# One VectorE instruction for the maxima of both banks of a sequence, and one for the shift of the second sequence

## The chip, the cores and the metric

One Trainium2 chip, all 8 cores. Every core runs the same program on its own 2 of the 16 sequences and holds a full copy of the weights; the cores exchange nothing. The metric is the device time of the slowest core in microseconds (us). It is 95.53 us for the kernel before, the median of 2 runs (95.44 and 95.62).

## The reference, cut to what matters

`x` and `ctx` are 16 sequences of 64 tokens with 128 features, in fp32. Nine layers follow each other: self attention, cross attention, MLP (`sa0`, `ca0`, `ff0`), cross attention, MLP (`ca1`, `ff1`), cross attention whose result replaces the ten tokens of highest score in each sequence (`ca2`), self attention, cross attention (`sa3`, `ca3`) and a mixture of 8 experts (`moe`). Each of the six attentions has 16 heads of width 8 and computes, per head,

```python
s = einsum('blhd,bmhd->bhlm', q, k)          # causal mask in sa0 only
p = softmax(s)                                # exp(s - max over keys) / sum
a = einsum('bhlm,bmhd->blhd', p, v)
```

The change lies in `s - max over keys`.

## The kernel before, in words

The instructions of every engine are written out by hand, in the order in which that engine runs them; semaphores order them between engines and, where one instruction of an engine reads what another one wrote, within an engine. Nothing is planned by a program. The layers run one after another, each on the whole of the core's 128 tokens, so nearly every step waits for the one before it.

An attention has its scores in PSUM tile `ps_s`, four banks of 512 fp32 columns: banks 0 and 1 for the first sequence, banks 2 and 3 for the second. A bank holds, in its first 256 columns, 4 slots of 64 keys; a slot is one head in the upper and one in the lower 64 partitions. The steps from the scores to the heads' outputs are:

1. TensorE, L803: 16 matmuls fill the four banks in order; the last of each bank raises `scores_ready`.
2. VectorE, `shift` (L530 to L545): for the first sequence a maximum per row and slot of bank 0, the same of bank 1 (L539, 128x256 into 128x4 each), then the subtraction for bank 0 alone (L545, 128x256). Then two maxima and two subtractions for banks 2 and 3. A subtraction waits for `row_max_ready` of its bank.
3. ScalarE, L393 to L397: bank 1 (`ACT_BANK`) is shifted here instead, in four instructions of 64 columns with the negated maximum as bias. They start when the maximum of bank 1 is ready. The tile `shifted` in SBUF takes what both engines write.
4. TensorE, L815 to L826: per bank, in the order 0, 1, 2, 3, a wait for that bank's shift and two transposes (L825) into the bank's other 256 columns.
5. ScalarE, L401 to L404: per bank the exponential of the transposed scores into `probs_t`, once `scores_turned` is raised.
6. TensorE, L830 to L842: per sequence a wait for both banks' exponentials (`probs_ready`), then 16 matmuls that sum the probabilities (`den_ready`) and 16 for the values (`o_ready`). They stand behind the transposes of all four banks in TensorE's order.
7. VectorE, `normalize` (L547 to L555): a reciprocal per sequence (L551), then a product per sequence (L555, `heads_out`). TensorE's output projection (L850) waits for these.

In `sa0` VectorE makes keys for `ca0` between steps 2 and 7, in `ca0` it takes statistics of the context there, and in `ca2` it finishes the token ranking (L608 to L611). In `ca2` ScalarE copies `x` (L369) between steps 3 and 5. The functions `keep_warm` (L663) issue small matmuls on zeros where TensorE would otherwise be idle.

Of the kernel before, what the change touches and what calls it, by code (L numbers as in the profile page):

```python
# [15 lines left out]
ALU = mybir.AluOpType  # L16
ACT = mybir.ActivationFunctionType
AX_X = mybir.AxisListType.X
# [4 lines left out]
P = 128  # L23
D = 128
SEQS, SEQ = 16, 64
SEQS_CORE = SEQS // CORES
HEADS, HD = 16, 8
STRIPS, HALVES, PAIRS, EVENS = 2, 2, 2, 2
SLOTS = PAIRS * EVENS
# [11 lines left out]
ACT_BANK = 1  # L41
# [78 lines left out]
def build(nc, x_in, ctx_in, weights, mlp_w, moe_w1, moe_w2, router_w, cols, rows, identity, tables, out):  # L120
    with ExitStack() as ctx:
        def sb(name, shape, dt=F32):
            return ctx.enter_context(nc.sbuf_tensor(name, shape, dt))

        def sem(name):
            return ctx.enter_context(nc.semaphore(name))
# [33 lines left out]
        row_max = sb("row_max", [P, SEQS_CORE * STRIPS, SLOTS])  # L160
        shifted = sb("shifted", [P, SEQS_CORE * STRIPS, SLOTS * SEQ])
# [24 lines left out]
        ps_s = ctx.enter_context(nc.psum_tensor("ps_s", [P, SEQS_CORE * STRIPS, 512], F32))  # L186
# [28 lines left out]
        scores_ready, row_max_ready, shift_done = sem("scores_ready"), sem("row_max_ready"), sem("shift_done")  # L215
# [140 lines left out]
        def _(act):  # L356
# [9 lines left out]
            def copy_x(n):  # L366

                act.wait_ge(y_ready, n + 1)
                nc.scalar.copy(x_sb[:, :], ps_y[:, 0:D]).then_inc(x_copied, 1)  # L369
# [20 lines left out]
            def attention(name):  # L390

                a = ATTNS.index(name)
                act.wait_ge(row_max_ready, SEQS_CORE * STRIPS * a + ACT_BANK + 1)  # L393
                for t in range(SLOTS):
                    keys_t = slice(t * SEQ, (t + 1) * SEQ)
                    ins = nc.scalar.activation(shifted[:, ACT_BANK, keys_t], ps_s[:, ACT_BANK, keys_t], ACT.Identity, bias=row_max[:, ACT_BANK, t:t + 1])  # L396
                ins.then_inc(act_shift_done, 1)  # L397
                if name == "ca2":
                    copy_x(LAYER["ff1"])

                for b in range(SEQS_CORE * STRIPS):  # L401
                    act.wait_ge(scores_turned, SEQS_CORE * STRIPS * a + b + 1)
                    turned = ps_s[:, b, SLOTS * SEQ:2 * SLOTS * SEQ].rearrange("p (j q) -> p j q", j=PAIRS)
                    nc.scalar.activation(probs_t[:, b], turned, ACT.Exp, scale=SCALE).then_inc(probs_ready, 1)  # L404
# [10 lines left out]
            act.wait_ge(ctx_turned, 1)  # L415
            nc.scalar.copy(feat["ctx"][:, :], ps_s[:, 0, 0:P]).then_inc(ctx_copied, 1)
            attention("sa0")

            place_values("ca0", ps_s[:, 0])
            attention("ca0")  # L420
            load_functions(ACT.Gelu_apprx_tanh, 1)

# [8 lines left out]
            place_values("ca1", ps_s[:, 0])  # L431
            load_functions(ACT.Exp, 2)
            attention("ca1")
            load_functions(ACT.Silu, 3)

# [29 lines left out]
        def _(dve):  # L465
            v = nc.vector
# [63 lines left out]
            def shift(name):  # L530


                a = ATTNS.index(name)
                for s in range(SEQS_CORE):
                    banks = range(s * STRIPS, (s + 1) * STRIPS)
                    scores = [ps_s[:, b, 0:SLOTS * SEQ].rearrange("p (t k) -> p t k", t=SLOTS) for b in banks]
                    for b in banks:
                        dve.wait_ge(scores_ready, SEQS_CORE * STRIPS * a + b + 1)
                        v.tensor_reduce(row_max[:, b], scores[b % STRIPS], AX_X, ALU.max, negate=(b == ACT_BANK)).then_inc(row_max_ready, 1)  # L539
                    for b in banks:  # L540
                        if b == ACT_BANK:
                            continue
                        dve.wait_ge(row_max_ready, SEQS_CORE * STRIPS * a + b + 1)
                        most = row_max[:, b].rearrange("p (t k) -> p t k", k=1).broadcast_to([P, SLOTS, SEQ])
                        v.tensor_tensor(shifted[:, b].rearrange("p (t k) -> p t k", t=SLOTS), scores[b % STRIPS], most, ALU.subtract).then_inc(shift_done, 1)  # L545

            def normalize(name):  # L547
                a = ATTNS.index(name)
# [16 lines left out]
            rope_keys("sa0")  # L565
            place_queries("sa0")
            shift("sa0")
            rope_keys("ca0")
            normalize("sa0")

            norm(LAYER["ca0"])
            place_queries("ca0")
            shift("ca0")

            dve.wait_ge(ctx_loaded, 16)
# [9 lines left out]
            norm(LAYER["ca1"])  # L585
            place_queries("ca1")
            shift("ca1")
            normalize("ca1")

# [12 lines left out]
            scores = ps_h[:, 2 * P:2 * P + SEQ]  # L602
# [57 lines left out]
        def _(pe):  # L660
            mm = nc.tensor.matmul

            def keep_warm(layer, wait, bank):  # L663


                for _ in range(WARM[layer].get(wait, 0)):
                    mm(bank[0:BLOCK_F, 0:WARM_N], zeros16[:, :].broadcast_to([P, BLOCK_F]), zeros16[:, :].broadcast_to([P, WARM_N]), start=True, stop=True)  # L667
# [71 lines left out]
            def attention(name):  # L739
                a, n = ATTNS.index(name), LAYER[name]  # L740
                b = LAYERS[n]
# [73 lines left out]
                for s in range(SEQS_CORE):  # L815
                    for g in range(STRIPS):
                        bank = s * STRIPS + g
                        keep_warm(name, f"shift{s}{g}", spare_in)
                        if bank == ACT_BANK:
                            pe.wait_ge(act_shift_done, a + 1)  # L820
                        else:
                            pe.wait_ge(shift_done, (SEQS_CORE * STRIPS - 1) * a + bank + (bank < ACT_BANK))
                        for j in range(PAIRS):
                            at = SLOTS * SEQ + j * BLOCK
                            ins = nc.tensor.transpose(ps_s[:, bank, at:at + HALVES * SEQ], shifted[:, bank, j * BLOCK:(j + 1) * BLOCK], ident[:, :])  # L825
                        ins.then_inc(scores_turned, 1)  # L826
# [96 lines left out]
            for b in LAYERS:  # L923
                if b["kind"] == "attn":
                    attention(b["name"])
                elif b["kind"] == "mlp":
                    mlp(b["name"])
                else:
                    experts()
# [127 lines left out]
```

## Time and profile before

| what | value |
|---|---|
| median of 2 runs | 95.53 us |
| the profiled execution's own time | 95.04 us |
| its span, slowest core (core 3) | 93.2 us |
| spans of the eight cores | 90.9 to 93.2 us |
| busy TensorE, VectorE, ScalarE | 84%, 49%, 47% of the span |
| L539, 24 instructions on VectorE | 9.0 us busy |
| L545, 18 instructions on VectorE | 6.9 us busy |
| L825, 48 transposes on TensorE | 9.7 us busy |

The span runs from a core's first to its last instruction; the device time has 1.84 us around it. An instruction's duration runs from its start to its end, and instructions of one engine overlap, so that they follow each other faster than their durations say. In the timeline a run of instructions of one form is merged: the first number is the start of the first, the second the time from there to the end of the last, and `xN` their count. The bracket gives the idle time before it and what ended that. `PEld` is TensorE's load of a stationary operand, `PE` its matmuls.

### The profile page before, as it was taken

To read this page: it belongs to the slowest core of one execution; us is meant where nothing else is said; L and a number is where in the kernel's file an instruction comes from. 1 tells how busy PE (TensorE), PEld (TensorE's weight loads), DVE (VectorE), ACT (ScalarE), POOL (GpSimd) and SP (SyncE) were. 2 spreads that over 40 slices of the span, in tenths; PEclk is the share of its full clock that TensorE was granted. 3 is DMA by queue.
4 is the path that set the end of the run, shared out by engine and by line. 5 is a ranking of instruction groups with operands and counts; after the bars stand their busy time and mean duration, and the time that the engine had idled before them with its cause. 6 is when DMAs were issued, how large, how long until landed. Compare 5 with 4: busy or idle time off the path is not lost.

```text
span 93.2 us, 2341 instructions; the slowest of 8 cores (90.9 to 93.2 us)
## 1 busy us (share of the span) xinstructions
PE 78.5 (84%) x947; PEld 59.8 (64%) x947; DVE 46.0 (49%) x156; ACT 44.1 (47%) x130; POOL 9.6 (10%) x20
## 2 busy tenths in 40 slices
PE   6979699975698967999898987599659879999990
PEld 4639457752376943968764855268326679999980
DVE  1326369635965054751278754964396517312211
ACT  0500336200788584693809002544159147888760
POOL 7501402300022020000001020002000200000000
PEclk9999999999999998599999999999999999999999
DMA  1899999999971000000000000000000000000000
GB/s 54 95 272 286 242 315 380 361 316 309 327 274 49 0 4 7 0 0 0 0 7 0 0 0 0 7 0 0 0 7 0 0 4 7 0 0 0 0 0 28
DMA packets 2890, 7.81 MB, mean 84 GB/s; under 512 B 576, under 2 KB 1600, under 8 KB 2624
## 3 DMA queue, kind: packets, MB, share of 16 engines
q1 hardware_dynamic: 2448, 7.50, 26.6%
q10 hardware_dynamic: 432, 0.17, 0.8%
q8 instruction: 7, 0.11, 0.5%
q14 instruction: 3, 0.02, 0.1%
HBM read 7.60 MB, written 0.07 MB: 82 GB/s over the span
## 4 chain that ended last, share of the span: by engine, by line
PE 60%; issue 14%; DVE 10%; ACT 5%; DMA 5%; POOL 1%; POOLq 1%; SPq 0%; DVEq 0%
PE ps_s L893 8%; PE ps_s L825 7%; PE ps_s L839 6%; DMA w_sb<-in_weights 5%; PE ps_s L803 4%; ACT shifted L396 4%; PE ps_q L910 4%; PE ps_k L910 4%; PE ps_y L850 3%; DVE row_max L539 3%; PE ps_q L714 3%; PE ps_y L679 2%; DVE feat_self L496 2%; PE ps_s L871 2%; PE ps_y L885 2%
## 5 line engine op out<-in xcount | busy, mean ns | idle before, releaser
L454 ACT ACTIVATE hid_e<-ps_s,cols_sb 128x128 f32<-128x128 f32 x32 | 11.4, 368 | 5.9 <-PE ps_s L893 4.1
L396 ACT ACTIVATE shifted<-ps_s,row_max 128x64 f32<-128x64 f32 x24 | 5.6, 315 | 15.4 <-DVE row_max L539 15.4
L825 PE MATMUL ps_s<-ident,shifted 128*128 128x128 f32 x48 | 9.7, 320 | 3.4 <-DVE shifted L545 2.2
L893 PE MATMUL ps_s<-feat_self,moe_sb 128*128 128x128 f32 x64 | 12.0, 277 | 0.5 <-DVE feat_self L496 0.5
L539 DVE TENSOR_REDUCE row_max<-ps_s 128x4 f32<-128x256 f32 x24 | 9.0, 415 | 5.6 <-PE ps_s L803 5.6
L825 PEld LDWEIGHTS ps_s<-ident,shifted 128*128 128x128 f32 x48 | 5.7, 155 | 7.8 <-DVE shifted L545 5.0
L893 PEld LDWEIGHTS ps_s<-feat_self,moe_sb 128*128 128x128 f32 x64 | 9.5, 192 | 0.7 <-DVE feat_self L496 0.7
L404 ACT ACTIVATE probs_t<-ps_s 128x256 f32<-128x256 f32 x24 | 8.9, 386 | 1.8 <-PE ps_s L825 1.6
L551 DVE RECIPROCAL rden<-ps_s 128x64 f32<-128x64 f32 x12 | 6.6, 558 | 4.4 <-PE ps_s L839 4.4
L364 ACT ACT_TABLE_LOAD x6 | 7.7, 1283 | 2.2 <-issue 2.1
L667 PE MATMUL ps_s<-zeros 128*32 128x256 bf16 x39 | 7.4, 352 | 1.5 <-POOL zeros L319 0.9
L803 PE MATMUL ps_s<-keys,queries 32*64 32x256 f32 x96 | 6.9, 401 | 2.0 <-DVE queries L528 1.1
L386 ACT COPY values<-ps_h 64x128 f32<-64x128 f32 x4 | 1.0, 260 | 12.5 <-PE ps_h L727 12.5
L545 DVE TENSOR_TENSOR shifted<-ps_s,row_max 128x256 f32<-128x256 f32 x18 | 6.9, 412 | 0.0
L327 POOL TENSOR_TENSOR rstd<-moments,minus_half 128x1 f32<-128x1 f32 x7 | 3.8, 549 | 29.7 <-DVE moments L486 29.7
L667 PEld LDWEIGHTS ps_s<-zeros 128*32 128x32 bf16 x39 | 4.3, 120 | 3.5 <-DMA w_sb<-in_weights 0.9
L910 PE MATMUL ps_q<-moe_sb,hid_e 128*128 128x128 f32 x32 | 6.3, 278 | 0.0
L910 PE MATMUL ps_k<-moe_sb,hid_e 128*128 128x128 f32 x32 | 5.8, 277 | 0.0
L803 PEld LDWEIGHTS ps_s<-keys,queries 32*64 32x64 f32 x96 | 3.1, 131 | 3.8 <-DVE queries L528 1.7
L496 DVE TENSOR_SCALAR feat_self<-ps_h,cols_sb 128x128 f32<-128x128 f32 x7 | 2.9, 410 | 4.7 <-PE ps_h L693 3.2
L839 PE MATMUL ps_s<-probs_t,tables_sb 128*32 128x64 f32 x192 | 5.2, 225 | 0.0
L714 PE MATMUL ps_q<-feat_self,w_sb 128*128 128x128 f32 x16 | 3.6, 335 | 1.8 <-DVE feat_self L496 1.5
(138 smaller groups left out, 130.7 us busy)
## 6 DMA issues: line engine op xcount, KB each, us to landing
moe_sb<-in_moe_w SPq DMA_DIRECT2D x2, 2048.0 KB, 17.2
w_sb<-in_weights SPq DMA_DIRECT2D x5, 256.0 KB, 9.7
mlp_sb<-in_mlp_w SPq DMA_DIRECT2D x2, 512.0 KB, 9.0
w_sb<-in_weights SPq DMA_DIRECT2D x1, 384.0 KB, 6.2
w_sb<-in_weights SPq DMA_DIRECT2D x1, 128.0 KB, 5.5
tables_sb<-in_tables SPq DMA_DIRECT2D x1, 120.0 KB, 5.4
tables_sb<-in_tables SPq DMA_DIRECT2D x1, 99.0 KB, 5.2
ident<-in_identity ACTq DMA_DIRECT2D x1, 64.0 KB, 2.5
```

The source lines that it names most:

```text
L364: nc.scalar.activation(act_junk[0:1, i:i + 1], ones_row[:, 0:1], func)
L396: ins = nc.scalar.activation(shifted[:, ACT_BANK, keys_t], ps_s[:, ACT_BANK, keys_t], ACT.Identity, bias=row_max[:, ACT_BANK, t:t + 1])
L404: nc.scalar.activation(probs_t[:, b], turned, ACT.Exp, scale=SCALE).then_inc(probs_ready, 1)
L454: nc.scalar.activation(hid_e[:, e % 2, c, :], ps_s[:, c, 0:P], ACT.Gelu, bias=col("moe", f"f{e}_{c}")).then_inc(expert_active, 1)
L539: v.tensor_reduce(row_max[:, b], scores[b % STRIPS], AX_X, ALU.max, negate=(b == ACT_BANK)).then_inc(row_max_ready, 1)
L545: v.tensor_tensor(shifted[:, b].rearrange("p (t k) -> p t k", t=SLOTS), scores[b % STRIPS], most, ALU.subtract).then_inc(shift_done, 1)
L667: mm(bank[0:BLOCK_F, 0:WARM_N], zeros16[:, :].broadcast_to([P, BLOCK_F]), zeros16[:, :].broadcast_to([P, WARM_N]), start=True, stop=True)
L803: ins = mm(dst, queries[f, s], keys[f, a, s].rearrange("p t k -> p (t k)"), start=not b.get("causal"), stop=True)
L825: ins = nc.tensor.transpose(ps_s[:, bank, at:at + HALVES * SEQ], shifted[:, bank, j * BLOCK:(j + 1) * BLOCK], ident[:, :])
L839: ins = mm(ps_s[k * BLOCK_F:(k + 1) * BLOCK_F, s * STRIPS + (what is not None), 0:SEQ], cells[:, h * HALF_F:h * HALF_F + BLOCK_F], probs_t ...
L893: mm(ps_s[:, c, 0:P], moe1_sb[:, e, c * P:(c + 1) * P], feat["self"][:, :], start=True, stop=True).then_inc(expert_hidden, 1)
L910: ins = mm(ps_e[e % 2][:, 0:D], hid_e[:, e % 2, c, :], moe2_sb[:, e, c, :], start=(c == 0), stop=(c == CH - 1))
```

## The change

The two maxima of a sequence become one instruction over both banks (128x512 into 128x8), always negated. It waits for both banks' scores. For the first sequence the shift of bank 0 stays one instruction of 256 columns, now an addition of the negated maximum. For the second sequence the two subtractions become one addition over both banks (128x512). Per attention VectorE issues 4 instructions instead of 7. `row_max_ready` now counts sequences, ScalarE waits for the first sequence's, and `shift_done` rises once per sequence: TensorE's transposes of banks 2 and 3 both wait for the one addition. Nothing else is touched.

```diff
@@ ScalarE, attention
-                act.wait_ge(row_max_ready, SEQS_CORE * STRIPS * a + ACT_BANK + 1)
+                act.wait_ge(row_max_ready, SEQS_CORE * a + 1)
@@ VectorE, shift
                 for s in range(SEQS_CORE):
-                    banks = range(s * STRIPS, (s + 1) * STRIPS)
-                    scores = [ps_s[:, b, 0:SLOTS * SEQ].rearrange("p (t k) -> p t k", t=SLOTS) for b in banks]
-                    for b in banks:
-                        dve.wait_ge(scores_ready, SEQS_CORE * STRIPS * a + b + 1)
-                        v.tensor_reduce(row_max[:, b], scores[b % STRIPS], AX_X, ALU.max, negate=(b == ACT_BANK)).then_inc(row_max_ready, 1)
-                    for b in banks:
-                        if b == ACT_BANK:
-                            continue
-                        dve.wait_ge(row_max_ready, SEQS_CORE * STRIPS * a + b + 1)
-                        most = row_max[:, b].rearrange("p (t k) -> p t k", k=1).broadcast_to([P, SLOTS, SEQ])
-                        v.tensor_tensor(shifted[:, b].rearrange("p (t k) -> p t k", t=SLOTS), scores[b % STRIPS], most, ALU.subtract).then_inc(shift_done, 1)
+                    banks = slice(s * STRIPS, (s + 1) * STRIPS)
+                    scores = ps_s[:, banks, 0:SLOTS * SEQ].rearrange("p b (t k) -> p b t k", t=SLOTS)
+                    dve.wait_ge(scores_ready, SEQS_CORE * STRIPS * a + (s + 1) * STRIPS)
+                    v.tensor_reduce(row_max[:, banks], scores, AX_X, ALU.max, negate=True).then_inc(row_max_ready, 1)
+                    dve.wait_ge(row_max_ready, SEQS_CORE * a + s + 1)
+                    if s == 0:
+                        most = row_max[:, 0].rearrange("p (t k) -> p t k", k=1).broadcast_to([P, SLOTS, SEQ])
+                        v.tensor_tensor(shifted[:, 0].rearrange("p (t k) -> p t k", t=SLOTS), scores[:, 0], most, ALU.add).then_inc(shift_done, 1)
+                    else:
+                        most = row_max[:, banks].rearrange("p b (t k) -> p b t k", k=1).broadcast_to([P, STRIPS, SLOTS, SEQ])
+                        v.tensor_tensor(shifted[:, banks].rearrange("p b (t k) -> p b t k", t=SLOTS), scores, most, ALU.add).then_inc(shift_done, 1)
@@ TensorE, attention
                         else:
-                            pe.wait_ge(shift_done, (SEQS_CORE * STRIPS - 1) * a + bank + (bank < ACT_BANK))
+                            pe.wait_ge(shift_done, SEQS_CORE * a + s + 1)
```

## Rows read from the trace of the kernel before

**Rows 1.** The page, its first line
```profile
span 93.2 us, 2341 instructions; the slowest of 8 cores (90.9 to 93.2 us)
```

**Rows 2.** Span and mean granted TensorE clock by core
```profile
core 0: 91.0 us, clock 1.000
...
core 3: 93.2 us, clock 0.982
```

**Rows 3.** Chain that ended last, sa3: start us, us, what
```profile
59.09 0.94 ACT shifted L396 x4
...
60.07 1.13 PE ps_s L825 x6
```

**Rows 4.** Timeline of ca3, core 3: start, us, engine, line
```profile
67.77 0.76 DVE L539 TENSOR_REDUCE row_max<-ps_s 128x4 f32<-128x256 f32 x2 [0.75 <-PE ps_s L803]
68.45 0.41 DVE L545 TENSOR_TENSOR shifted<-ps_s,row_max 128x256 f32<-128x256 f32 x1
68.56 0.93 ACT L396 ACTIVATE shifted<-ps_s,row_max 128x64 f32<-128x64 f32 x4 [2.86 <-DVE row_max L539]
...
68.92 0.44 PE L825 MATMUL ps_s<-ident,shifted 128*128 128x128 f32 x2 [0.75 <-DVE shifted L545]
...
69.44 0.74 DVE L545 TENSOR_TENSOR shifted<-ps_s,row_max 128x256 f32<-128x256 f32 x2
...
69.55 1.13 PE L825 MATMUL ps_s<-ident,shifted 128*128 128x128 f32 x6 [0.19 <-ACT shifted L396]
...
70.02 1.08 ACT L404 ACTIVATE probs_t<-ps_s 128x256 f32<-128x256 f32 x3 [0.25 <-PE ps_s L825]
70.61 0.27 PEld L839 LDWEIGHTS ps_s<-probs_t,tables_sb 128*32 128x32 f32 x16 [0.17 <-issue]
...
71.10 1.10 DVE L551 RECIPROCAL rden<-ps_s 128x64 f32<-128x64 f32 x2 [0.92 <-PE ps_s L839]
...
71.15 0.27 PEld L839 LDWEIGHTS ps_s<-probs_t,tables_sb 128*32 128x32 f32 x16
...
72.12 0.34 DVE L555 TENSOR_TENSOR heads_out<-ps_s,rden 128x64 f32<-128x64 f32 x2
```

**Rows 5.** The same timeline in short windows, which split the merged runs
```profile
67.08 0.66 PE L803 MATMUL ps_s<-keys,queries 32*64 32x256 f32 x8 [0.38 <-DVE queries L528]
...
69.77 0.41 DVE L545 TENSOR_TENSOR shifted<-ps_s,row_max 128x256 f32<-128x256 f32 x1
...
70.24 0.20 PEld L825 LDWEIGHTS ps_s<-ident,shifted 128*128 128x128 f32 x2
...
70.71 0.39 ACT L404 ACTIVATE probs_t<-ps_s 128x256 f32<-128x256 f32 x1
```

**Rows 6.** VectorE's groups by line: busy us, mean ns, idle before
```profile
L520 DVE TENSOR_TENSOR keys<-ps_k,tables_sb 128x512 f32<-128x512 f32 x1 | 0.7, 691 | 0.6 <-PE ps_k L714 0.6
```

**Rows 7.** Timeline of ca0, two VectorE instructions, the second reads the first's result
```profile
21.41 0.28 DVE L506 TENSOR_TENSOR rope_q<-ps_q,tables_sb 128x128 f32<-128x128 f32 x1
21.72 0.29 DVE L507 TENSOR_TENSOR queries<-rope_q 128x128 f32<-128x128 f32 x1
```

**Rows 8.** Chain that ended last, a pair of TensorE matmuls in the experts
```profile
77.26 0.22 PE ps_s L893 x2
```

**Rows 9.** Timeline of ca2, ScalarE
```profile
49.69 0.28 ACT L369 COPY x_sb<-ps_y 128x128 f32<-128x128 f32 x1
...
49.83 1.59 ACT L404 ACTIVATE probs_t<-ps_s 128x256 f32<-128x256 f32 x4
```

**Rows 10.** ca1 on core 3: a window's busy us by engine, PEclk, DMA; three timeline rows
```profile
36.00:40.00 4.00, 4.00 (x28) 3.01 (x28) 2.41 (x7) 1.84 (x7) 0.00 (x0) 0.58 0.02 4
...
36.67 0.75 DVE L539 TENSOR_REDUCE row_max<-ps_s 128x4 f32<-128x256 f32 x2 [0.75 <-PE ps_s L803]
...
38.33 1.88 PE L825 MATMUL ps_s<-ident,shifted 128*128 128x128 f32 x8
...
41.65 0.34 DVE L555 TENSOR_TENSOR heads_out<-ps_s,rden 128x64 f32<-128x64 f32 x2
```

## The prediction

> **What bounds the kernel now.** I read the page first, then spans and clocks by core, the chain of waits, VectorE's groups by line, and last the timeline of one attention in short windows. The page's span is that of core 3 [rows 1]; its clock mean of 0.982 against 1.000 on core 0 [rows 2] says that part of it ran at the lower of TensorE's two clocks. No engine is busy all the time, and no loop repeats a steady state: the kernel is one chain of dependent steps, so a step costs what it delays the next engine by. In the chain the stretch from the scores to the transposes goes through VectorE, then ScalarE's shift of bank 1, then six transposes [rows 3]. But the chain hides a tie there, and the timeline of ca3 shows it [rows 4, 5]. VectorE does its seven instructions without a pause, from 67.77 to 70.18 (the last subtraction starts at 69.77 and lasts 0.41). The load for bank 3's transposes starts at 70.24, 0.06 after that end. So bank 3, the last, is paced by VectorE's last subtraction, not by ScalarE and not by TensorE. Behind it hang two things: TensorE starts the first sequence's sums at 70.61, 0.37 after bank 3's load, because they stand behind all transposes; and bank 3's exponential starts at 70.71, 0.47 after the same load, and ends at 71.10, when the second sequence's sums start (71.15). The two reciprocals take these up at 71.10 and just behind each other, and heads_out follows at 72.12. What the change does to this stretch it does six times, once per attention.
>
> **First maximum.** It now needs both banks. The first reduction starts at 67.77, when eight matmuls, two banks' worth, have ended (67.08 + 0.66 = 67.74) [rows 4, 5]. So bank 1 is there almost at once: between 0 and 0.33 us later (its own reduction followed at queue distance without idle time), and I take 0.06. No row has a maximum over 512 columns. The subtraction and the maximum of 256 columns take the same 0.41 us, and a product of 512 columns from PSUM takes 0.69 [rows 6]. I take 0.69 for both new wide forms; twice the queue distance of 0.33 (0.66) and twice 0.41 (0.82) bound it. The maxima are there at 67.83 + 0.69 = 68.52. The old pair ended at 67.77 + 0.76 = 68.53. ScalarE's shift of bank 1 therefore starts at 68.56 as before: nothing gained or lost.
>
> **Shift of bank 0.** Before, the subtraction started at 68.45 without waiting, since its maximum was long ready. Now the addition reads what the instruction ahead of it wrote. The price of such a wait is 0.03 us from end to start (21.69 to 21.72) [rows 7], where independent instructions overlap by 0.41 - 0.33 = 0.08. It runs 68.55 to 68.96, 0.10 later. Bank 0's transposes slip from 68.92 to 69.02 and end near 69.46, still before bank 1's start at 69.55 [rows 4]: hidden, with 0.09 to spare; beyond that each 0.1 would be 0.1 on bank 1.
>
> **Second sequence.** The maximum starts one queue distance behind the addition, 68.55 + 0.33 = 68.88, and ends at 69.57. The addition over both banks waits for it, 69.60, and ends at 70.29. Before, bank 2 was ready at 69.85 and bank 3 at 70.18. So three instructions fewer do not shorten the queue: the three overlaps of 0.08 and small fixed costs that are saved go into two exposed waits and the late start, and the end slips by 0.11.
>
> **What is late next.** Bank 2's transposes used to run under bank 3's subtraction. Now both banks are released at 70.29: bank 2 loads at 70.35, bank 3 a pair behind it. A pair of full-rate fp32 matmuls is 0.22 us long in the chain [rows 8]; I take that as the distance (in the stretch at half clock it is 0.43, see below). Bank 3 loads at 70.57 instead of 70.24: 0.33 later. The first sequence's sums start at 70.94 instead of 70.61, also 0.33 later. The exponential of bank 2 starts at 70.35 + 0.47 = 70.82. Bank 3's could start at 71.04, but must follow bank 2's on ScalarE. A copy of 128 columns is followed 0.14 after its start by the next instruction [rows 9]; for 256 columns I take 0.27, between 0.14 and the 0.35 of the three exponentials of rows 4, which wait for transposes. So it starts at 71.09 and ends at 71.48 instead of 71.10: 0.38 later. The second reciprocal and both heads_out follow that. In sa0, ca0 and ca2 VectorE's other work between shift and reciprocals slips by 0.11, less than the reciprocals' 0.33, and stays hidden.
>
> **The sum.** 0.11 (VectorE's end) + 0.22 (bank 3 behind bank 2) + 0.05 (exponentials) = 0.38 us per attention, six times 2.3 us. The span goes from 93.2 to 95.5, the profiled execution from 95.04 to 97.3. That execution was 0.49 under the median of the runs; on the median the forecast is 95.53 + 2.3 = 97.8 us, slower by 2.4%.
>
> **A rule weighed against this.** The Trainium skill, "VectorE: DVE Perf Modes", section "The TRN2 errata — SBUF-src ops pay a fixed extra latency per instruction", says that the fixed part is paid per instruction and advises tiles of 512 elements or more. It gives (N + 151)/0.96 ns for an fp32 tensor_tensor, 691 ns at 512, which is what rows 6 show. By that rule alone the change would gain; its case is the first rival.
>
> **Rivals.**
> *The shorter queue wins; not slower.* From 256 to 512 columns an instruction grows by 0.69 - 0.41 = 0.28, of a queue distance of 0.33, so 0.05 per instruction is fixed, and three fewer save 0.16. If the additions didn't expose the waits, following at 0.61 instead of 0.72, VectorE would end at 67.83 + 0.61 + 0.33 + 0.61 + 0.69 = 70.07, 0.11 earlier than now. Then 0.22 - 0.11 + 0.05 = 0.16 per attention, six times 1.0: 96.5 us, within 2%. It decides only if the end comes before 69.91 (70.18 - 0.27), where nothing is left of the loss. Against it: rows 7 show the wait. Chance 0.08.
> *More stretches at the lower clock.* TensorE idles 0.3 us longer per attention before bank 2. On core 3 the window of 36 to 40 has a granted clock of 0.58, part of it at 1.2 GHz; the attention in it takes from 36.67 to 41.99, 5.32 us, where ca3 takes 67.77 to 72.46, 4.69 [rows 4, 10]. One more such stretch on the slowest core adds 0.63: 98.4 us; two, 99.1. For it: the clock of core 3 fell just in an attention, while core 0, with the same program, had none such [rows 2], so little decides it. Against it: the fillers and all other idle gaps stay. Chance 0.13.
> *The lower clock hides a part.* In that same stretch the eight transposes run back to back, 1.88 us for 8, 0.43 per bank, and VectorE is not their pace [rows 10]. There the change costs perhaps 0.1 instead of 0.38. If the slowest core has such a stretch in a shift again, the sum is 5 x 0.38 + 0.1 = 2.0: 97.5 us. Chance 0.09.
> *No effect on the end,* since something not shown paces the sums: 95.5 us, chance 0.03; and a real gain of over 2% (under 93.6), for which I see no mechanism, 0.02. The forecast itself has 0.65.
>
> **Range and chances.** The forecast's own range is 97.3 to 98.3: the exponentials' distance moves it by -0.3 to +0.5 over six attentions, 0.66 instead of 0.69 for three wide instructions by -0.5, and the pair distance and the 0.06 by a few tenths; 0.82 for three would give 99.9 and is far from rows 6. With the rivals on either side the range is 97.0 to 98.8. A change of 2%, about what a measurement of this kernel can tell from no change, is 97.44. Slower by more: most of the forecast (0.61), the clock (0.13) and over half of the hidden part (0.05), 0.79. Within 2%: the rest of these, the shorter queue and no effect, 0.19. Faster 0.02.
>
> **What would show it.** In ca3 of the changed kernel: one reduction of about 0.69 us starting 0.06 after the place of the old one; ScalarE's shift of bank 1 at the same distance as now (0.79 after the first scores are taken up); an addition over 128x512 that starts some 0.03 after the second reduction ends and ends 2.5 us after the first reduction's old start (now 2.41); four transposes in one run behind it; two exponentials some 0.27 apart; and heads_out 4.73 after the reduction's start, against 4.35. Wrong would be: a wide form that takes 0.8 or 0.5 us; bank 1's scores coming 0.2 later; an idle time on ScalarE before bank 3's exponential; or a clock that is lower on more cores than now.

## The result, and the profile of the changed kernel

The changed kernel takes 98.3 us (median of 12 runs) against 95.37 us for the kernel before (median of 10, 94.57 to 95.93); the ratio is 1.025, 95% interval 1.018 to 1.032. Measured once more beside other kernels it was 98.43 against 94.87 us, ratio 1.036, 1.032 to 1.040. The ratios are taken from the executions in which neither die was in its slower state, the medians from all; so the first pair of medians gives 1.031 and not 1.025. Both intervals lie above 1: slower, by 2.5 to 3.6%. Only the second lies wholly above 2%, and why the two differ by a per cent isn't shown. Forecast were 97.8 us and 2.4%, range 97.0 to 98.8.

Spans and mean granted TensorE clock by core, changed kernel; they answer to [rows 2]:

```profile
core 3: 93.7 us, clock 1.000
...
core 5: 93.4 us, clock 1.000
core 6: 96.5 us, clock 0.965
```

Two cores kept the full clock throughout. They took 93.4 and 93.7 us, where core 0 took 91.0 before [rows 2]: 2.4 to 2.7 us more with no clock in it. What precedes the first scores is a part of these spans, and differs from core to core. Without it, the difference can be read from the first reduction of all to the end of ca3's heads_out, on core 0 before and on core 3 of the changed kernel:

```profile
10.75 0.76 DVE L539 TENSOR_REDUCE row_max<-ps_s 128x4 f32<-128x256 f32 x2 [1.50 <-PE ps_s L803]
...
69.84 0.34 DVE L555 TENSOR_TENSOR heads_out<-ps_s,rden 128x64 f32<-128x64 f32 x2
```
```profile
10.94 0.69 DVE L538 TENSOR_REDUCE row_max<-ps_s 128x8 f32<-128x512 f32 x1 [1.56 <-PE ps_s L803]
```

Before it is 70.18 - 10.75 = 59.43 us. In the changed kernel, whose first reduction stands 0.06 later in its attention, it is 72.83 - 10.94 + 0.06 = 61.95: 2.52 more. On the same two cores each of five attentions grows from 4.69 to 5.09 us, and ca0 to 5.20. So the chain is read on core 3. Its timeline of ca3, which answers to [rows 4]:

```profile
67.80 0.69 DVE L538 TENSOR_REDUCE row_max<-ps_s 128x8 f32<-128x512 f32 x1 [0.81 <-PE ps_s L803]
68.53 0.93 ACT L396 ACTIVATE shifted<-ps_s,row_max 128x64 f32<-128x64 f32 x4 [2.86 <-DVE row_max L538]
68.53 0.42 DVE L542 TENSOR_TENSOR shifted<-ps_s,row_max 128x256 f32<-128x256 f32 x1
68.87 0.68 DVE L538 TENSOR_REDUCE row_max<-ps_s 128x8 f32<-128x512 f32 x1
69.00 0.20 PEld L825 LDWEIGHTS ps_s<-ident,shifted 128*128 128x128 f32 x2 [1.32 <-DVE shifted L542]
...
69.51 0.20 PEld L825 LDWEIGHTS ps_s<-ident,shifted 128*128 128x128 f32 x2 [0.30 <-ACT shifted L396]
69.58 0.69 DVE L545 TENSOR_TENSOR shifted<-ps_s,row_max 128x512 f32<-128x512 f32 x1
70.33 0.42 PEld L825 LDWEIGHTS ps_s<-ident,shifted 128*128 128x128 f32 x4 [0.62 <-DVE shifted L545]
70.33 0.66 PE L825 MATMUL ps_s<-ident,shifted 128*128 128x128 f32 x4 [0.39 <-DVE shifted L545]
70.80 0.66 ACT L404 ACTIVATE probs_t<-ps_s 128x256 f32<-128x256 f32 x2 [0.44 <-PE ps_s L825]
70.91 0.27 PEld L839 LDWEIGHTS ps_s<-probs_t,tables_sb 128*32 128x32 f32 x16 [0.17 <-issue]
...
71.41 1.16 DVE L551 RECIPROCAL rden<-ps_s 128x64 f32<-128x64 f32 x2 [1.14 <-PE ps_s L839]
...
71.52 0.27 PEld L839 LDWEIGHTS ps_s<-probs_t,tables_sb 128*32 128x32 f32 x16
...
72.49 0.34 DVE L555 TENSOR_TENSOR heads_out<-ps_s,rden 128x64 f32<-128x64 f32 x2
```

The reader sees each step of the forecast here.

- VectorE waits 0.81 us before the first reduction instead of 0.75 [rows 4]: bank 1's scores come 0.06 later.
- Each wide form lasts 0.68 to 0.69.
- The addition of bank 0 starts 0.04 after the end of the maximum that it reads (67.80 + 0.69 = 68.49, 68.53).
- ScalarE's shift of bank 1 starts at the same place as before, 0.73 after a reduction that starts 0.06 later, together 0.79.
- All four transposes of banks 2 and 3 are one run of 0.66. Two alone take 0.44 [rows 4], so the second bank is 0.22 behind the first.

One short window of ScalarE gives the start of bank 3's exponential:

```profile
71.08 0.38 ACT L404 ACTIVATE probs_t<-ps_s 128x256 f32<-128x256 f32 x1
```

It is 0.28 behind bank 2's (70.80). From the first reduction to the end of heads_out it is 72.83 - 67.80 = 5.03, plus 0.06 for the later start, 5.09 us; before, 72.46 - 67.77 = 4.69 [rows 4]. The attention lost 0.40 us, forecast 0.38.

VectorE's groups on core 3, which answer to [rows 6]:

```profile
L538 DVE TENSOR_REDUCE row_max<-ps_s 128x8 f32<-128x512 f32 x12 | 8.2, 686 | 5.2 <-PE ps_s L803 5.2
...
L545 DVE TENSOR_TENSOR shifted<-ps_s,row_max 128x512 f32<-128x512 f32 x6 | 4.1, 691 | 0.2
...
L542 DVE TENSOR_TENSOR shifted<-ps_s,row_max 128x256 f32<-128x256 f32 x6 | 2.5, 424 | 0.2
```

VectorE's busy time for these steps falls, from 9.0 + 6.9 = 15.9 us to 14.8, and the kernel gets slower: busy time of an engine that works in bursts says nothing of when its last result is there.

### The profile page after: what moved, and what is told of

Read it like the earlier page. It is cut to its first block, busy times and chain, and to the rows that moved or that the text cites. A ratio compares the mean times of both kernels' runs of the same rounds, so it can differ in the third digit from the quotient of the medians.

```text
span 96.5 us, 2323 instructions; the slowest of 8 cores (93.2 to 96.5 us)
## 1 busy us (share of the span) xinstructions
PE 80.3 (83%) x947; PEld 60.8 (63%) x947; DVE 46.0 (48%) x138; ACT 44.2 (46%) x130; POOL 9.6 (10%) x20
## 4 chain that ended last, share of the span: by engine, by line
PE 58%; DVE 18%; issue 15%; DMA 3%; POOL 2%; ACT 1%; POOLq 1%; DVEq 0%
PE ps_s L893 8%; PE ps_s L839 6%; DVE row_max L538 5%; PE ps_s L803 5%; PE ps_s L825 4%; PE ps_q L910 4%; PE ps_k L910 4%; PE ps_y L850 3%; DMA x_sb<-in_x 3%; DVE shifted L545 3%; PE ps_q L714 3%; PE ps_y L679 2%; DVE feat_self L496 2%; PE ps_s L871 2%; PE ps_k L714 2%
## 5 line engine op out<-in xcount | busy, mean ns | idle before, releaser
L396 ACT ACTIVATE shifted<-ps_s,row_max 128x64 f32<-128x64 f32 x24 | 5.6, 314 | 15.9 <-DVE row_max L538 15.9
L538 DVE TENSOR_REDUCE row_max<-ps_s 128x8 f32<-128x512 f32 x12 | 8.2, 686 | 6.6 <-PE ps_s L803 6.6
L803 PE MATMUL ps_s<-keys,queries 32*64 32x256 f32 x96 | 7.4, 429 | 2.0 <-DVE queries L528 1.1
L839 PE MATMUL ps_s<-probs_t,values 128*32 128x64 f32 x192 | 5.1, 227 | 0.0
L376 ACT ACTIVATE keys<-ps_k,tables_sb 128x128 f32<-128x128 f32 x12 | 3.4, 370 | 3.3 <-PE ps_k L714 3.3
```

The source lines that it names most:

```text
L538: v.tensor_reduce(row_max[:, banks], scores, AX_X, ALU.max, negate=True).then_inc(row_max_ready, 1)
L803: ins = mm(dst, queries[f, s], keys[f, a, s].rearrange("p t k -> p (t k)"), start=not b.get("causal"), stop=True)
L839: ins = mm(ps_s[k * BLOCK_F:(k + 1) * BLOCK_F, s * STRIPS + (what is not None), 0:SEQ], cells[:, h * HALF_F:h * HALF_F + BLOCK_F], probs_t ...
```

## The experiments

The yardstick is ca3 on a core at full clock: from the first reduction's start to the end of heads_out, plus 0.06 where the first reduction is wide. (The expectations count from the first scores instead, 0.03 earlier: their 5.12 is the 5.09 here, and their 4.87 is 4.84.)

**One half of the change: the maxima.** Its edit to the changed kernel, with a signal per bank again:

```diff
+                    for b in range(s * STRIPS, (s + 1) * STRIPS):
+                        if b == ACT_BANK:
+                            continue
+                        most = row_max[:, b].rearrange("p (t k) -> p t k", k=1).broadcast_to([P, SLOTS, SEQ])
+                        v.tensor_tensor(shifted[:, b].rearrange("p (t k) -> p t k", t=SLOTS), scores[:, b % STRIPS], most, ALU.add).then_inc(shift_done, 1)
```

> One part of the change alone: the maxima of a sequence are one instruction, the shifts of banks 2 and 3 stay one instruction each with a signal each. Theory (the loss is mostly that bank 3's transposes fall behind bank 2's): VectorE's stretch ends 2.57 us after the first reduction's start against 2.41 before, no pair of transposes is queued, so about 0.16 us per attention, 1.0 us in all, ratio 1.010. Rival (the wide maxima and the waits behind them are the loss): as much as the whole change, about 0.40 us per attention, ratio 1.025.

VectorE's timeline of ca3, core 3:

```profile
66.69 0.69 DVE L538 TENSOR_REDUCE row_max<-ps_s 128x8 f32<-128x512 f32 x1 [0.81 <-PE ps_s L802]
...
68.47 0.76 DVE L544 TENSOR_TENSOR shifted<-ps_s,row_max 128x256 f32<-128x256 f32 x2
...
71.16 0.34 DVE L554 TENSOR_TENSOR heads_out<-ps_s,rden 128x64 f32<-128x64 f32 x2
```

71.50 - 66.69 + 0.06 = 4.87, 0.18 more than before (expected 0.16). The ratio is 1.016, 1.008 to 1.025; the 1.010 expected lies inside, near the lower end. The last addition ends 2.54 + 0.06 = 2.60 after the old place of the first reduction, against 2.41 before: all of the 0.18 is VectorE's own lateness, and nothing is queued behind it. The rival, that the maxima are the whole loss, falls.

**The other half: the addition.** Its edit to the kernel before:

```diff
+                    else:
+                        dve.wait_ge(row_max_ready, SEQS_CORE * STRIPS * (a + 1))
+                        most = row_max[:, both].rearrange("p b (t k) -> p b t k", k=1).broadcast_to([P, STRIPS, SLOTS, SEQ])
+                        v.tensor_tensor(shifted[:, both].rearrange("p b (t k) -> p b t k", t=SLOTS), scores, most, ALU.add).then_inc(shift_done, 1)
```

> The other part alone: maxima per bank as before, one addition over banks 2 and 3, one signal for both. Theory: the addition ends 2.47 us after the first reduction's start (0.06 later than the last subtraction before), then 0.22 for bank 3 behind bank 2 and 0.05 on ScalarE: 0.33 us per attention, 2.0 us in all, ratio 1.021. Rival (the maxima are the loss): 0.06 us per attention at most, ratio 1.000 to 1.004.

VectorE's timeline of ca3, core 1:

```profile
67.66 0.76 DVE L540 TENSOR_REDUCE row_max<-ps_s 128x4 f32<-128x256 f32 x2 [0.75 <-PE ps_s L806]
...
69.44 0.69 DVE L548 TENSOR_TENSOR shifted<-ps_s,row_max 128x512 f32<-128x512 f32 x1
...
72.35 0.34 DVE L558 TENSOR_TENSOR heads_out<-ps_s,rden 128x64 f32<-128x64 f32 x2
```

72.69 - 67.66 = 5.03, 0.34 more (expected 0.33); ratio 1.028, 1.008 to 1.048. The addition ends 2.47 after the first reduction's start, 0.06 later than before, so 0.28 of the 0.34 lies behind VectorE. The halves add up to 0.52, more than the 0.40 of both together: the lateness of VectorE is 0.18 and 0.06 apart, but 0.12 together, since behind the wide maxima the wide addition (0.69) ends 0.07 earlier than two narrow ones (0.76).

**The release alone.** The kernel before with one edit on TensorE, and no instruction of VectorE changed:

```diff
-                            pe.wait_ge(shift_done, (SEQS_CORE * STRIPS - 1) * a + bank + (bank < ACT_BANK))
+                            pe.wait_ge(shift_done, (SEQS_CORE * STRIPS - 1) * a + (1 if s == 0 else SEQS_CORE * STRIPS - 1))
```

> The kernel before with one edit on TensorE: the transposes of bank 2 wait for the last subtraction too, as those of bank 3 do. No instruction of VectorE changes. Theory: the distance of the two banks' transposes costs 0.22 us and the exponentials 0.05, so 0.27 us per attention, 1.6 us in all, ratio 1.017. Rival (TensorE and ScalarE have slack there, VectorE alone sets the loss): no change, ratio 1.000.

VectorE and TensorE in ca3, core 3:

```profile
67.55 0.76 DVE L539 TENSOR_REDUCE row_max<-ps_s 128x4 f32<-128x256 f32 x2 [0.75 <-PE ps_s L803]
...
69.21 0.75 DVE L545 TENSOR_TENSOR shifted<-ps_s,row_max 128x256 f32<-128x256 f32 x2
...
72.17 0.34 DVE L555 TENSOR_TENSOR heads_out<-ps_s,rden 128x64 f32<-128x64 f32 x2
```
```profile
70.01 0.65 PE L825 MATMUL ps_s<-ident,shifted 128*128 128x128 f32 x4 [0.25 <-DVE shifted L545]
```

72.51 - 67.55 = 4.96, 0.27 more, as expected. VectorE ends where it ended before (2.41), and the same run of four transposes as in the changed kernel appears. The median of four was 97.43 us (95.70 to 97.74) against 95.31; four so far apart don't settle a ratio, and this experiment rests on the timeline. With it the changed kernel's 0.40 is split: 0.27 to 0.28 from the two banks that are released together, shown by this run, which changes nothing else, and 0.12 from VectorE's end, read in the changed kernel's timeline. TensorE and ScalarE have no slack there.

**The waits alone.** The changed kernel with the same four instructions in the order maximum, maximum, addition, addition:

```diff
                     v.tensor_reduce(row_max[:, banks], scores(s), AX_X, ALU.max, negate=True).then_inc(row_max_ready, 1)
+                for s in range(SEQS_CORE):
+                    banks = slice(s * STRIPS, (s + 1) * STRIPS)
                     dve.wait_ge(row_max_ready, SEQS_CORE * a + s + 1)
```

> The changed kernel with both wide maxima ahead of both additions, so that no addition stands right behind the maximum that it reads. Theory: VectorE's stretch gets shorter by the two exposed waits, the end comes 2.28 us after the first reduction's start, 0.13 before that of the kernel before; 0.22 for the pair and 0.05 on ScalarE remain, so 0.14 us per attention, 0.8 us in all, ratio 1.009. Rival (the waits cost nothing, a wide form costs as much as two narrow ones): no shorter than the changed kernel, ratio 1.025.

VectorE's timeline of ca3, core 3:

```profile
66.98 1.29 DVE L539 TENSOR_REDUCE row_max<-ps_s 128x8 f32<-128x512 f32 x2 [0.81 <-PE ps_s L806]
68.18 0.42 DVE L545 TENSOR_TENSOR shifted<-ps_s,row_max 128x256 f32<-128x256 f32 x1
68.51 0.68 DVE L548 TENSOR_TENSOR shifted<-ps_s,row_max 128x512 f32<-128x512 f32 x1
...
71.41 0.34 DVE L558 TENSOR_TENSOR heads_out<-ps_s,rden 128x64 f32<-128x64 f32 x2
```

In the attention the theory held: the two maxima overlap by 0.08 (1.29 for two of 0.69), VectorE ends 2.27 after the old place of the first reduction, 0.14 earlier than before, and 71.75 - 66.98 + 0.06 = 4.83 is only 0.14 above the kernel before. In the time it failed: 98.07 us, the median of four, against 95.31; the ratio 1.035, 1.017 to 1.053, rests on one execution, and 1.009 was expected. Core 3, at full clock, had 92.6 us; the slowest cores had a lower clock:

```profile
core 2: 95.0 us, clock 0.946
core 3: 92.6 us, clock 1.000
...
core 7: 96.0 us, clock 0.929
```

**Fillers.** So the clock was tried by itself: small matmuls on zeros in TensorE's waits. For the changed kernel:

```diff
-    "ca0": dict(turn=2, o0=4),
+    "ca0": dict(turn=2, h=3, shift00=4, shift01=1, shift10=2, o0=4),
-    "ca1": dict(o0=4),
+    "ca1": dict(h=3, shift01=1, shift10=2, o0=4),
-    "sa3": dict(turn=4, o0=4),
-    "ca3": dict(o0=4),
+    "sa3": dict(turn=4, h=3, shift00=4, shift01=1, shift10=2, o0=4),
+    "ca3": dict(h=3, shift00=4, shift01=1, shift10=2, o0=4),
```

> The changed kernel with small matmuls on zeros in TensorE's waits of ca0, ca1, sa3 and ca3: three before the layer's normalised input is ready, four before bank 0's transposes (none there in ca1), one before bank 1's, two before bank 2's. Theory (the clock of some cores falls in these attentions because TensorE does too little there, and the slowest core is one that had it): no stretch at 0.5 of full clock inside ca0, ca1, sa3, ca3; each attention as long as in the changed kernel (5.12 us from the first scores to heads_out), all eight spans within 1 us of 93.5, ratio 1.010 to 1.015 against 1.025 without the fillers. Rival (the clock falls for other reasons, or the fillers come in the way): stretches at the lower clock as often, ratio 1.025 or above.

> The kernel before with the same fillers, without the two before bank 2's transposes. Theory: the slowest core loses its stretch at the lower clock, spans 91 to 92 us (93.2 without), ratio 0.98 to 0.99. Rival: no fewer such stretches, ratio 1.00 or a few tenths of a per cent above.

The third kernel is the one with the maxima first, with `shift00=8` in ca0, sa3 and ca3 (4 in ca1) and `h=3`; beside it the changed kernel ran again, unaltered. The fillers differ from kernel to kernel, as the maxima first have none before banks 1 and 2.

> Both wide maxima ahead of both additions, as in the third experiment, with fillers on TensorE: three before the normalised input, eight before bank 0's transposes in ca0, sa3 and ca3, three and four in ca1. Theory (that order shortens every attention to 4.87 us from the first scores to heads_out against 5.12 in the changed kernel, but TensorE's longer wait before bank 0 lets the clock fall on more cores, which took the gain back): hardly any stretch at 0.5 of full clock is left, the mean span of the eight cores is 0.9 to 1.1 us above that of the kernel before with fillers (91.7), 92.6 to 92.8, the slowest core 93.5 to 94. Rival (the wide maxima cost something that the attention's timeline doesn't show): mean span 94 or more.

> The changed kernel once more, beside e9 on one chip. Theory: undisturbed cores 93.3 to 93.7 us against 91.0 to 91.4 of the kernel before (2.4 from the chain of each attention), the slowest core 96.0 against 93.3, since more cores have a stretch at the lower clock; ratio 1.025 to 1.030. Rival (the clock plays no part): the slowest core's span grows no more than the undisturbed one's, 2.4 us, ratio 1.025.

From the spans and clocks of the eight cores in every run of each kernel (means over the runs; a core counts as slowed with a mean clock under 0.99; of the changed kernel's first measurement one run, with four cores at a clock of 0.80, is left out). The kernel before was measured three times. Its row stands for the one beside the first two kernels with fillers; beside "changed, again" and "maxima first, fillers" the four numbers were 4.4, 91.2, 92.15 and 93.2 (17 runs), beside "maxima first" 4.7, 91.2, 92.2 and 93.5 (7 runs):

| kernel | runs | slowed cores per run | fastest core | mean core | slowest core | ratio of times |
|---|---|---|---|---|---|---|
| before | 17 | 4.2 | 91.3 | 92.15 | 93.3 | 1 |
| changed, first | 12 | 5.8 | 93.6 | 94.70 | 96.2 | 1.025 (1.018 to 1.032) |
| changed, again | 6 | 6.5 | 93.9 | 95.05 | 96.4 | 1.036 (1.032 to 1.040) |
| changed, fillers | 6 | 0.8 | 93.6 | 94.35 | 95.6 | 1.036 (1.030 to 1.041) |
| before, fillers | 12 | 0.4 | 90.9 | 91.66 | 92.7 | 0.995 (0.990 to 1.000) |
| maxima first | 4 | 6.2 | 92.4 | 94.31 | 96.1 | 1.035 (1.017 to 1.053) |
| maxima first, fillers | 13 | 0.8 | 92.0 | 92.71 | 93.8 | 1.003 (0.998 to 1.008) |

The fillers do what they should to the clock: slowed cores almost vanish in all three. A window of ca3 in the order maxima first, the first row core 7 without fillers, the second core 4 with them:

```profile
69.00:77.00 8.00, 6.85 (x91) 5.31 (x92) 4.03 (x12) 3.97 (x10) 0.55 (x1) 0.57 0.01 2
```
```profile
66.00:74.00 8.00, 6.98 (x117) 4.79 (x117) 4.83 (x13) 3.67 (x10) 0.55 (x1) 1.00 0.02 4
```

The granted clock (third number from the end) is 0.57 and 1.00. What a slow stretch costs is seen on core 6 of the changed kernel, where ca3 fell into one:

```profile
69.86 0.69 DVE L538 TENSOR_REDUCE row_max<-ps_s 128x8 f32<-128x512 f32 x1 [0.81 <-PE ps_s L803]
...
75.34 0.34 DVE L555 TENSOR_TENSOR heads_out<-ps_s,rden 128x64 f32<-128x64 f32 x2
```

75.68 - 69.86 + 0.06 = 5.88 against 5.09 on core 3: 0.79 us. The kernel before has the same on core 5, whose granted clock was 0.50 from 67 to 70 us:

```profile
65.52 0.76 DVE L539 TENSOR_REDUCE row_max<-ps_s 128x4 f32<-128x256 f32 x2 [0.75 <-PE ps_s L803]
...
70.82 0.34 DVE L555 TENSOR_TENSOR heads_out<-ps_s,rden 128x64 f32<-128x64 f32 x2
```

71.16 - 65.52 = 5.64, 0.95 more than at full clock.

For the order maxima first the clock was about half of the loss. Against the kernel before, the mean core loses 2.1 us without fillers and 1.05 with fillers on both sides; the slowest core 2.6 to 2.8, and 1.1. What stays is the chain, 6 x 0.14 and the 0.12 of the stall below. The ratio of 1.003 hides this, because it compares a kernel with fillers to one without. The longest wait of TensorE there may be the one before bank 0, whose addition comes last of three; but the fillers in several places were only tried together.

For the changed kernel the clock's part is not settled. The mean core loses 2.55 us without fillers by the first measurement and 2.9 by the second, and 2.7 with fillers on both sides; the slowest core 2.9, 3.2, and 2.9. The chain accounts for 2.5 of this, and the clock's part lies within a few tenths of nothing, which the two measurements of one kernel differ by too. That more cores are slowed than before is plain, 5.8 and 6.5 against 4.2 to 4.4. And in the first execution that was profiled of each kernel the clock did add to the slowest core: between the first reduction and the end of ca3, 1.25 us on core 6 of the changed kernel (63.20 against core 3's 61.95), and 0.63 on core 3 before (60.06 against 59.43). In the run once more the fastest core (93.9) and the ratio lie a little above what was expected of them.

Four expectations failed: the time of the maxima first, the ratio of the kernel before with fillers (0.995, neither 0.98 to 0.99 nor 1.00 and above; its slowest core 92.7, not below 92), and two of the changed kernel with fillers. The eight spans of the latter are not within 1 us of 93.5: core 7 took 95.3 at full clock. Its first reduction starts late, and all that follows with it (core 4, then core 7):

```profile
10.94 0.69 DVE L538 TENSOR_REDUCE row_max<-ps_s 128x8 f32<-128x512 f32 x1 [1.83 <-PE ps_s L803]
```
```profile
12.61 0.69 DVE L538 TENSOR_REDUCE row_max<-ps_s 128x8 f32<-128x512 f32 x1 [2.15 <-PE ps_s L803]
```

That is 1.67 us up to the first scores, before anything that the change touches. The chain to this reduction leads on core 7 back to the transfer of the weights, which ends at 6.20. Core 3 of the kernel before had it too (its first reduction started at 12.40, core 0's at 10.75), and core 6 of the changed kernel without fillers (12.54): the slowest core is one that starts late as well as one at a lower clock. And the changed kernel did not become faster with fillers, 98.12 us, although its slowest span fell from 96.4 to 95.6: the time outside the slowest span, 1.7 to 1.9 us in every run without fillers, was 2.4 to 2.9 in four of its six runs, and 1.8 to 3.0 in the kernel before with fillers. In the 13 runs with the maxima first and fillers it was 1.8 again. Why is open.

**A stall in one attention.** In ca0 of the changed kernel the two heads_out do not follow each other as in ca3. VectorE's timeline in two short windows, core 3:

```profile
26.39 0.16 DVE L555 TENSOR_TENSOR heads_out<-ps_s,rden 128x64 f32<-128x64 f32 x1
```
```profile
26.63 0.23 DVE L555 TENSOR_TENSOR heads_out<-ps_s,rden 128x64 f32<-128x64 f32 x1
```

They start 0.24 apart and end at 26.86, where the pair in ca3 takes 0.34 from start to end, 0.13 less. None of the eight cores of the changed kernel has the pair of ca0 in under 0.45, and on core 0 of the kernel before it takes 0.34. The kernel ran once with six more instructions ahead of it:

```diff
+            for i in range(6):
+                v.memset(pad_junk[:, i:i + 1], 0.0)
             norm(LAYER["sa0"])
```

> The changed kernel with six memsets of one column on VectorE ahead of the first layer norm, where it waits for x anyway. In the changed kernel the second heads_out of ca0 starts 0.12 us later behind the first than in every other attention. Theory (a stall at a fixed place in VectorE's stream of instructions, near its 60th): the place moves six instructions forward in the work, into the wait for the sums, and ca0 takes 5.12 us from the first scores to heads_out like the others. Rival (a disturbance at that time of the run or by that data): still 5.24.

The same pair in ca0 on core 0, and the attention's first reduction:

```profile
21.90 0.69 DVE L539 TENSOR_REDUCE row_max<-ps_s 128x8 f32<-128x512 f32 x1 [0.81 <-PE ps_s L806]
...
26.58 0.34 DVE L556 TENSOR_TENSOR heads_out<-ps_s,rden 128x64 f32<-128x64 f32 x2
```

The gap is gone, on all eight cores, and the attention takes 26.92 - 21.90 + 0.06 = 5.08 us, like the others. From the first reduction to the end of ca3 core 0 takes 61.83, 0.12 less than the changed kernel's core 3, so the stall does not come back in another attention. It sits at a place in VectorE's stream of instructions and not in the work. What happens at that place wasn't found.

**Without a result:** the kernel before with the subtraction of bank 0 on GpSimd. It was written and never ran, so whether VectorE's end can be moved forward that way stays open. No kernel here was measured as faster than the kernel before by more than the half per cent of the fillers, whose interval reaches 1.000.

## Why the prediction was right, and where it missed

98.3 us lies in the range and 0.5 above the forecast, with the mechanism that was forecast. The rise is less well met than that: 2.3 us were forecast, the medians rose by 2.9 and, measured again, by 3.6. The base of 95.53, the median of two runs, was luck: on the 94.87 of the second measurement the same rise gives 97.2, which is 1.3 under its 98.43.

**First maximum:** right to 0.01. 0.06 for bank 1, 0.69 for the wide form, ScalarE's start unmoved.

**Shift of bank 0, hidden:** right. The wait cost 0.03 to 0.04. Bank 0's transposes load at 69.00 and bank 1's at 69.51, with idle time between.

**Second sequence:** the end of VectorE's stretch was put 0.11 later; 0.12 was measured (70.27 + 0.06 against 67.80, 2.53, and 2.41 before).

**Late next:** right in both terms. The distance of the pair was taken from the experts at 0.22 and is 0.22; the exponentials' distance was worked out as 0.27 and is 0.28. The experiment that changes only the release shows the two, 0.27 us, without any wide instruction.

**The sum:** 0.38 per attention, measured 0.40. VectorE's other work in sa0, ca0 and ca2 stayed hidden, as forecast: sa0 and ca2 grow by 0.40 like ca3. The step that missed is "What the change does to this stretch it does six times": in ca0 another 0.12 came from the stall, which no row of before showed. With it the chain gives 6 x 0.40 + 0.12 = 2.5 us, forecast 2.3, and 2.52 is what the timelines show. One bound of the range was added up wrongly: 0.82 for three wide instructions gives 6 x 3 x 0.13 = 2.3 us more, 100.1 and not 99.9.

**The clock:** taken as a rival with 0.13 that adds 0.63 on the slowest core. In the two executions profiled first it did just that, 1.25 against 0.63 us. Over all runs slowed cores went from 4.2 to 4.4 of eight to 5.8 and 6.5, so one sign of being wrong that the prediction names, a lower clock on more cores, did appear. The argument against it, that all other idle gaps stay, was too weak. How much of the 0.4 to 1.1 us between the chain's 2.5 and the measured rise it makes is not settled, since the fillers took little or nothing off the loss.

**The lower clock hides a part:** ca3 at the lower clock takes 5.64 us before and 5.88 in the changed kernel, 0.24 more where 0.40 is lost at full clock. So a part was hidden there, less than forecast (0.1 left), and since the stretches don't cover the same part of ca3 the 0.24 is rough. It did not make the kernel's loss smaller than the forecast.

**The rival that ends on the other side,** a shorter VectorE queue, fell by rows 7: both additions do expose their waits. The experiment with the maxima first hides them and gets a VectorE end of 2.27, before 2.41, and the attention is still 0.14 longer than before, where this rival worked out 0.16; the six together and the stall are about the 1.05 us that the mean core loses with fillers on both sides. So its sum was right and its condition false. The rule of the Trainium skill ("VectorE: DVE Perf Modes", "The TRN2 errata — SBUF-src ops pay a fixed extra latency per instruction") agrees with the trace in its price, 691 ns at 512 columns and 691 measured; as advice to make tiles larger it did not help here, since the consumers took the result in halves.

## What to carry to other kernels

Merging two instructions whose consumers work on each half saves one fixed cost and delays the first half by the whole second one; count what the consumer did meanwhile, here 0.22 us of transposes and 0.05 of an exponential against 0.07 saved per merged pair (0.69 instead of 0.76). Before reordering an engine's queue, look at where each result is read: a reader right behind its writer pays the wait, 0.03 us plus the 0.08 of lost overlap. And when a kernel's slowest core sets the time, read the chain on cores at full clock first, then ask separately what the change does to TensorE's waits.

## What the runs showed of the hardware that was not expected

- VectorE lost 0.12 us at one place of its instruction stream, on all eight cores of the changed kernel; six instructions more in front moved it out of the work.
- A shorter chain was not faster: with the maxima first the attentions were 0.26 us shorter than in the changed kernel and the time was about the same (98.07 and 98.3 us), while the mean clock was 0.967 against 0.977. Matmuls on zeros in the waits brought it to 0.997 and the time down by 2.4 us, though on another chip.
- With fillers the time outside the slowest core's span grew from 1.8 to as much as 3.0 us in two kernels and not in a third.
